# A batch's products in one run: the three products of a slice side by side, in place of high products first and low products one batch later

### Which function is being tuned?

```python
# h = L0_gnn_h, W = L1_gnn_W, b = L1_gnn_b
x = layernorm(x + 0.9 * (adj @ x) + 0.1 * h)
fc_sc = x @ W + b
d = sum(adj, axis=1)
d_inv_sqrt = 1.0 / (sqrt(d) + 1e-8)
laplacian = adj * d_inv_sqrt[:, None] * d_inv_sqrt[None, :]
x = layernorm(x + laplacian @ fc_sc)
```

### Which lines change?

The functions `highs` and `lows` become one, `split_products`. It waits for the low part of its own batch n, and issues for each slice the product of the low operand with the high part, that of the high operand with the high part, and that of the high operand with the low part. The semaphore `highs_used` goes; ScalarE now waits, before it overwrites a high buffer, for all the products of the batch three before.

```diff
--- before.py
+++ after.py
@@ -237,7 +237,6 @@
         x_low = sem("x_low")
         high_ready = sem("high_ready")
         low_ready = sem("low_ready")
-        highs_used = sem("highs_used")
         multiplied = sem("multiplied")
         acc_copied = sem("acc_copied")
         part_stored = sem("part_stored")
@@ -480,8 +479,7 @@
                 t = n % RING
                 act.wait_ge(adj_loaded[t], 16 * (n // RING + 1))
                 if n >= HIGHS + WHOLE:
-                    act.wait_ge(highs_used, n - HIGHS + 1 - WHOLE)
-                    act.wait_ge(low_ready, n - HIGHS + 1 - WHOLE)
+                    act.wait_ge(multiplied, n - HIGHS + 1)
                 nc.scalar.copy(high[n % HIGHS][:, :, :], adj_in[:, t, :, :]).then_inc(high_ready, 1)
 
             def copy_sums(e):
@@ -678,29 +676,24 @@
                                             start=n == first_batch[v] and s == 0, stop=False)
                 last.then_inc(multiplied, 1)
 
-            def highs(n):
+            def split_products(n):
+
                 v, c, k = batches[n]
-                to, split, begins, _ = targets(n)
+                t = n % RING
+                to, split, begins, ends = targets(n)
                 if n == WHOLE or visits[v] == (FIRST, 0, 0) and k == 0:
                     pe.wait_ge(x_low, c + 1)
                 if visits[v][0] != FIRST:
                     pe.wait_ge(y_high, 2 * c + 2)
                     pe.wait_ge(y_low, 2 * c + 2)
                 bank_free(n)
-                pe.wait_ge(high_ready, n + 1 - WHOLE)
-                for s in range(BATCH):
-                    for u in (1, 0):
-                        last = nc.tensor.matmul(to, split[:, k * BATCH + s, u, :], high[n % HIGHS][:, s, :],
-                                                start=begins and s == 0 and u == 1, stop=False)
-                last.then_inc(highs_used, 1)
-
-            def lows(n):
-                t, k = n % RING, batches[n][2]
-                to, split, _, ends = targets(n)
                 pe.wait_ge(low_ready, n + 1 - WHOLE)
                 for s in range(BATCH):
-                    last = nc.tensor.matmul(to, split[:, k * BATCH + s, 0, :], low[:, t, s, :],
-                                            start=False, stop=ends and s == BATCH - 1)
+                    at = k * BATCH + s
+                    nc.tensor.matmul(to, split[:, at, 1, :], high[n % HIGHS][:, s, :], start=begins and s == 0, stop=False)
+                    nc.tensor.matmul(to, split[:, at, 0, :], high[n % HIGHS][:, s, :], start=False, stop=False)
+                    last = nc.tensor.matmul(to, split[:, at, 0, :], low[:, t, s, :], start=False,
+                                            stop=ends and s == BATCH - 1)
                 last.then_inc(multiplied, 1)
 
             def to_rows(e):
@@ -734,11 +727,8 @@
                 if n < WHOLE:
                     whole(n)
                 else:
-                    highs(n)
-                if n > WHOLE:
-                    lows(n - 1)
+                    split_products(n)
                 beside(n)
-            lows(TOTAL - 1)
             for n in range(TOTAL, END):
                 beside(n)
```

### What does the profiler show before the change?

How to read it: one execution, slowest core, us unless ns; L and a number is a source line. 1 busy time by engine, 2 the same in 40 slices (tenths; PEclk the granted TensorE clock), 3 DMA queues, 4 the chain that set the end, 5 groups by cost and what they waited for, 6 DMA issues and landing times.

```text
span 1445.8 us, 16402 instructions
## 1 busy us (share of the span) xinstructions
PE 1422.2 (98%) x6328; PEld 1174.0 (81%) x6328; DVE 1272.0 (88%) x1066; ACT 1112.8 (77%) x1074; POOL 35.8 (2%) x73
## 2 busy tenths in 40 slices
PE   6999999999999999999999999999999999999997
PEld 3888888888888888888888888888888888888886
DVE  4899989999999999999998888988888889888885
ACT  5888788888888887878777777777777777777774
POOL 0000000000000000000000000000000000000000
PEclk9999999999999999999999999999999999999999
DMA  8999999999999999999999999999999999999993
GB/s 330 421 420 420 408 376 406 396 397 392 394 392 396 398 396 402 398 399 394 382 419 401 383 380 402 382 398 382 388 394 385 408 384 392 387 384 389 371 401 120
DMA packets 80623, 559.05 MB, mean 387 GB/s; under 512 B 9379, under 2 KB 9634, under 8 KB 15138
## 3 DMA queue, kind: packets, MB, share of 16 engines
q1 hardware_dynamic: 75426, 541.23, 94.5%
q0 software_dynamic: 5120, 16.78, 3.0%
HBM read 549.58 MB, written 8.39 MB: 386 GB/s over the span
## 4 chain that ended last, share of the span: by engine, by line
PE 96%; issue 2%; DMA 1%; ACT 0%; SPq 0%; DVE 0%; POOLq 0%; POOL 0%
PE acc L693 63%; PE acc L702 32%; DMA x_raw<-in_x_dram 1%; PE nat L722 0%; PE nat L711 0%; PE side L722 0%; ACT x_raw L465 0%; ACT high L485 0%; SPq L282 0%; DVE x_sum L318 0%; ACT normed L558 0%; POOLq L142 0%; POOL out_dram L617 0%; SPq L294 0%; SPq L293 0%
## 5 line engine op out<-in xcount | busy, mean ns | idle before, releaser
L339 DVE TENSOR_TENSOR low<-adj_in,high 128x2048 fp32r<-128x2048 f32 x510 | 1145.8, 2286 | 87.9 <-ACT high L485 86.4
L485 ACT CAST high<-adj_in 128x2048 fp32r<-128x2048 f32 x510 | 973.3, 1917 | 306.1 <-PE acc L693 277.7
L693 PE MATMUL acc<-high,x_split 128*128 128x512 f32 x2288 | 568.8, 391 | 7.3 <-ACT high L485 7.3
L693 PEld LDWEIGHTS acc<-high,x_split 128*128 128x128 f32 x2288 | 429.2, 188 | 97.2 <-ACT high L485 6.9
L693 PE MATMUL acc<-high,y_split 128*128 128x512 f32 x1792 | 444.2, 390 | 0.0
L693 PEld LDWEIGHTS acc<-high,y_split 128*128 128x128 f32 x1792 | 335.2, 188 | 68.9
L702 PE MATMUL acc<-low,x_split 128*128 128x512 f32 x1144 | 306.3, 390 | 0.0
L702 PEld LDWEIGHTS acc<-low,x_split 128*128 128x128 f32 x1144 | 215.2, 188 | 45.2
L702 PE MATMUL acc<-low,y_split 128*128 128x512 f32 x896 | 239.5, 389 | 0.0
L702 PEld LDWEIGHTS acc<-low,y_split 128*128 128x128 f32 x896 | 168.2, 188 | 35.0
L404 DVE TENSOR_TENSOR side<-side,part_in 128x512 f32<-128x512 f32 x8 | 5.6, 700 | 28.2 <-PE side L722 28.2
(11 more groups left out here) (58 smaller groups left out, 265.3 us busy)
## 6 DMA issues: line engine op xcount, KB each, us to landing
adj_in<-in_adj_dram SPq DMA_DIRECT2D x511, 1024.0 KB, 7.1
h_in<-in_L_gnn_h_dram POOLq DMA_DIRECT2D x16, 256.0 KB, 6.4
part_scratch<-normed POOLq DMA_DIRECT2D x16, 256.0 KB, 6.8
part_in<-part_scratch POOLq DMA_DIRECT2D x16, 256.0 KB, 5.7
out_dram<-normed POOLq DMA_DIRECT2D x16, 256.0 KB, 6.8
x_raw<-in_x_dram SPq DMA_DIRECT2D x7, 512.0 KB, 9.2
adj_in<-in_adj_dram SPq DMA_DIRECT2D x2, 512.0 KB, 6.3
x_raw<-in_x_dram SPq DMA_DIRECT2D x2, 256.0 KB, 4.5
```

Source lines behind the costliest of these rows:

```text
L339: nc.vector.tensor_tensor(low[:, t, :, :], adj_in[:, t, :, :], high[n % HIGHS][:, :, :].bitcast(F32), ALU.subtract).then_inc(low_ready, 1)
L485: nc.scalar.copy(high[n % HIGHS][:, :, :], adj_in[:, t, :, :]).then_inc(high_ready, 1)
L693: last = nc.tensor.matmul(to, split[:, k * BATCH + s, u, :], high[n % HIGHS][:, s, :], start=begins and s == 0 and u == 1, stop=False)
```

### How long did it take before?

| what | before |
|---|---|
| median of 3 runs | 1447.27 us (1447.21 to 1448.4) |
| the profiled execution | 1447.61 us, span 1445.8 us |
| TensorE matmul busy | 1422.2 us (98%) |
| TensorE weight load busy | 1174.0 us (81%) |
| VectorE busy | 1272.0 us (88%) |
| ScalarE busy | 1112.8 us (77%) |
| transfers of `adj` and the rest | 559.05 MB, mean 387 GB/s |
| TensorE's waits for ScalarE's high parts | 7.3 us, 2 times |
| ScalarE's idle time before the high part, ended by TensorE's products | 277.7 us, 351 times |
| VectorE's idle time before the low part, ended by the high part | 86.4 us, 154 times |
| VectorE's longest run of side work, addition of h and statistics (612.02 to 614.19 us) | 2.2 us |
| VectorE, addition of x (two of 0.69 us, L348 and L350) | 1.4 us |
| VectorE, low part of y (L389 and L391, 630.03 to 631.2 us) | 1.3 us with its hand-over |
| granted TensorE clock | 0.996 of full |

### What happened to the run time?

Change in run time: +6.1%.

The changed kernel takes 1535.66 us (median of 4 runs, 1535.27 to 1536.92) against 1447.51 us for the kernel before in the same measurements. The ratio is 1.061, with a 95% interval of 1.0598 to 1.0623: it is 88 us slower. The profiled execution has a span of 1535.1 us.

What follows compares the result with a forecast made beforehand. The prediction took TensorE to set the pace, with VectorE nearly as full. Losses of 51 us (first part), 13 us (second part) and 10 us (preparing x) summed to 74, cut to 70 us for overlap: 1517 us, range 1475 to 1560 us.

Steps and rivals of the forecast that it cites:

- the side that was given 0.82: Whole kernel: slower by over 0.2%, chance 0.82; within 0.2% had 0.06, faster by over 0.2% had 0.12.
- The way to the other side: A product right behind one with the same operand runs quicker than 227 ns: about 1420 us; faster had chance 0.12.
- The ring of 7.3 us against three batches of 8.16 us, 0.8 us of slack: Split batches: high part 1.92, low part 2.29, products 2.72, hand-over 0.4 us; slack was some 4 us before.
- The 0.4 us of hand-over: Estimated hand-over time within the 7.3 us loop of a high buffer.
- The bursts of the first part, 3.2 us a block: First part: side work longer than the slack stops TensorE 3.2 us in each of 16 blocks, 51 us.
- the addition of h with the statistics: First part, VectorE: 2.2 us in all, less 0.43 us of idle time and the slack, brings 0.9 us.
- the normalisation: First part, ScalarE: groups of 1.50 and 1.28 us in a row, less 0.8 us idle and slack; TensorE waits 1.3 us.
- the low part of y: First part, VectorE: 1.3 us of work behind ScalarE's groups brings 0.8 us more waiting.
- the addition of x: First part: brings 0.2 us of waiting a block.
- The preparation of x, 10 us: Preparing x: seven times some 1.5 us, 10 us.
- The last part, 0.8 us a block, 13 us: Second part: about 0.8 us lost for each of 16 blocks, 13 us.
- The 4 us that were taken off for overlapping waits: Whole kernel: a little given back where waits overlap, taking the sum from 74 to 70 us.

### Why was the prediction right, and which of its terms were off?

The main cause: the change makes a batch of products start only when its low part is there, and frees a buffer of high parts only at the batch's end. So ScalarE and VectorE, which make the high and the low parts, run less than one microsecond ahead of TensorE, and bursts of side work longer than that stop TensorE. In the last part (the product with y) the burst is lengthened by a wait: VectorE's instructions stand in order, and its addition there waits for a product of TensorE itself. Two runs show it. With the change's order of products kept, but a fourth high buffer (and seven buffers of loaded batches in place of eight) and VectorE's addition in the last part moved one batch later, the kernel takes 1448.99 us, against 1535.66 us with the change and 1447.76 us before in the same rounds, a ratio of 1.0009 (0.9999 to 1.0018). With the buffer freed at the batch's end, but the low part awaited only ahead of the low products, it takes 1450.31 us.

- **That the time is slower, 1517 us in a range of 1475 to 1560 us.** It came out at 1535.66 us, in the range, on the side that was given 0.82. The lost time is 88 us; 70 us were forecast.
- **That the order of the products is neither a gain nor a cost.** Right: with both waits and the old order the kernel takes 1535.82 us. The way to the other side, that a product right behind one with the same operand runs quicker, didn't come about. In the changed kernel a product starts 0.23 us after the one before whether it has the same operand or not, and there are 6328 weight loads as before. The Trainium skill, page "TensorE: Matmul & The Clock Gate", section "Back-to-back issue gap", gives about 131 ns a product for a sustained stream of weight loads and products at 512 columns, and about 216 ns for an isolated gap. This kernel's 227 ns, each with a weight load of its own, lie above both, and the measurement decides.
- **The ring of 7.3 us against three batches of 8.16 us, 0.8 us of slack.** The ring is the way from the release of a high buffer over the high part and the low part to the products that use them, and to the next release. Right, in mechanism and in size: in a stretch without side work a low part is ready 0.95 us before its batch begins, and where TensorE has to wait for a low part, its product starts 0.05 or 0.14 us after it, so that 0.8 to 0.9 us are left. The 0.4 us of hand-over were an estimate. The trace shows 0.25 us from the first product of the next batch to the high part, 0.03 us to the low part and up to 0.14 us to the product, together 0.4 us. Restoring slack gives the time back by dose where only this ring counts. In the first part a block costs 2.9 us more than before with the change, 1.1 us more when the buffer is freed 0.9 us earlier, and nothing with a fourth buffer.
- **The bursts of the first part, 3.2 us a block.** Measured 2.9 us, so the total is close, but in part by luck. In the block that was read, the addition of h with the statistics stops TensorE for 0.96 us (0.9 forecast), the normalisation for 1.0 us (1.3), the low part of y for another 0.47 us (0.8), and the addition of x not at all (0.2). That is 2.4 us. Some 0.1 us more at each of the three stops, by which the second product behind a stop comes late, was not in the sum.
- **The preparation of x, 10 us.** Measured 14.9 us up to ScalarE's first evacuation (its first copy of a block's sums), of which a fourth buffer gives back all but 0.1 us. TensorE's products are 13.1 us late there: it stops six times, first for 2.5 us and then five times for 2.0 us, once for each chunk but the first of the seven, which is prepared in the kernel's start and delays nothing. The other 1.8 us are ScalarE's lead over TensorE, which is smaller than before at that point. The burst on ScalarE was under-sized: 0.20, 2.45 and 1.05 us follow one another there, 3.7 us in all, which less ScalarE's 0.8 us of idle time and the slack leaves about 2 us a chunk in place of 1.5.
- **The last part, 0.8 us a block, 13 us.** This is the term that failed. The last part takes 27.6 us more from its first to its last evacuation, 1.8 us a block. The forecast gives no working for it; 0.8 us is what VectorE's addition and statistics, 2.0 us, leave less its 0.43 us of idle time and the slack, if they start when VectorE comes to them. But VectorE has to wait there for TensorE's dense product (the block's small product with W), 2.05 us at the block that was read, which uses up its whole lead. From the dense product's end to the next batch's products it is 4.4 us, against the 2.7 us that TensorE has to do. A fourth high buffer doesn't help: with it the last part still took 655.8 us (653.3 with the change, 625.7 before). With the addition alone moved one batch later it took 624.0 us, and the whole kernel 1506.0 us, 29.7 us less.
- **The missing 18 us.** The profiled executions are 89.3 us apart, 19 us more than the 70 us of the forecast. Of these some 15 us are the last part and some 5 us the preparation of x. The 4 us that were taken off for overlapping waits were not given back, and the first part, with the stretch between the two parts, was some 4 us cheaper than forecast. That the total came out as near as this owes something to the last of these.
- **Which of the two waits costs more.** Freed after the high products, with the low part still awaited at the batch's start, the kernel takes 1501.19 us. Freed at the batch's end, but with the low part awaited only ahead of the low products, 1.8 us into the batch, it takes 1450.31 us, 2.5 us above the kernel before. The start with the low part is the dear one, because both rings, through the buffers and through the dense product, close in the low part.

The Trainium skill, page "Perfetto Trace Analysis", section "Optimization Strategy", says that the same gap repeating on the engine that should be saturated can mean too few buffers. For the first part this case agrees: a fourth buffer made TensorE busy for 520 of 520 us. In the last part the gap repeats as regularly and isn't a matter of buffers; there it came from VectorE's wait for a product of TensorE, and went when the addition moved one batch later.

### What carries over to other kernels?

In a pipeline of several engines, add up one turn of the ring (from the release of a buffer to the need for what it holds) and compare what is left of its turns with the longest burst of side work, not with mean busy shares: VectorE at 94% and ScalarE at 82% cost nothing while they could run ahead, and 88 us once they couldn't. Then look for waits inside the helper's own stream of instructions for the engine it is meant to feed: here such a wait used up VectorE's whole lead, and a fourth buffer did not bring it back. When an order of work is changed for its own sake, ask which operand each wait now asks for, and put that wait as late as its first use.

### What did the runs show of the hardware?

- Two neighbouring products with the same operand of x or y are no quicker than others: in the changed kernel the products follow every 0.23 us whether the operand changes or not, and with such neighbours in a kernel that keeps TensorE busy the time is 1448.99 us, against 1447.76 us before without them. The pages show 6328 weight loads of 188 ns each, shorter than the 0.23 us from one product to the next.
- A stop of TensorE costs more than the wait that the profile lists. In the changed kernel TensorE waits 28.3 us in 44 times for low parts in the first part, which is 43.9 us longer, and 25.1 us in 15 times in the last part, which is 27.6 us longer. One stop shows why:

```profile
1099.16 0.39 PE L695 MATMUL acc<-low,y_split 128*128 128x512 f32 x1
1101.23 0.47 PE L693 MATMUL acc<-high,y_split 128*128 128x512 f32 x1 [1.68 <-DVE low L338]
1101.54 0.40 PE L694 MATMUL acc<-high,y_split 128*128 128x512 f32 x1
```

  The last product ahead of the stop counts as busy for 0.39 us, though products start every 0.23 us in a run, which hides 0.16 us of the stop; and the second product behind it starts 0.31 us after the first (0.33 us at 667.14 us) in place of 0.23 us. With some 0.25 us more for each stop, and 1.9 us of waits for ScalarE's copy of the sums, the two parts come to an estimated 42 and 29 us. The same 0.25 us a stop is most of the growth of TensorE's busy time, from 1422.2 to 1445.9 us.
- TensorE's stops of up to some 2 us did not lower its granted clock: 0.995 over the changed kernel, 1.00 in both stretches shown.
- With a ring of 7 loaded batches in place of 8, in the kernel with four high buffers, ScalarE waited 36.4 us for transfers, and the windows of the first part show TensorE busy throughout.
